# Softmax denominators of an attention layer: all adds on VectorE instead of shared with Pool

**Profile.** How to read it: one execution, slowest core, us unless ns; L and a number is a source line. 1 busy time by engine, 2 the same in 40 slices (tenths; PEclk the granted TensorE clock), 3 DMA queues, 4 the chain that set the end, 5 groups by cost and what they waited for, 6 DMA issues and landing times.

```text
span 1592.7 us, 18498 instructions; the slowest of 8 cores (1588.7 to 1592.7 us)
## 1 busy us (share of the span) xinstructions
PE 1490.4 (94%) x6848; PEld 663.8 (42%) x6848; DVE 683.3 (43%) x690; ACT 426.6 (27%) x475; POOL 364.3 (23%) x315
## 2 busy tenths in 40 slices
PE   5899988888888889999999999999999999999997
PEld 2344333333333334554444444444444444444443
DVE  0244999999999963530310301302203103013047
ACT  0012766666676720451011010010010010110122
POOL 7001555554454540046010010100100100100000
PEclk9999999999999989999999999999999999999998
DMA  9940234110101197056266093191380570840613
GB/s 158 158 69 27 41 54 67 27 27 14 27 14 41 53 196 122 1 92 105 42 106 106 0 144 68 18 166 29 52 147 14 88 124 0 128 84 1 105 53 159
DMA packets 42391, 116.60 MB, mean 73 GB/s; under 512 B 4032, under 2 KB 16320, under 8 KB 41152
## 3 DMA queue, kind: packets, MB, share of 16 engines
q0 software_dynamic: 38128, 96.48, 38.8%
q1 hardware_dynamic: 4176, 18.94, 3.3%
HBM read 203.49 MB, written 8.39 MB: 133 GB/s over the span
## 4 chain that ended last, share of the span: by engine, by line
PE 72%; DVE 16%; issue 5%; ACT 2%; DMA 2%; POOL 1%; DVEq 0%; ACTq 0%; POOLq 0%
PE ps L316 25%; PE ps L300 24%; PE ps L252 7%; DVE accD L448 4%; PE ps L287 3%; DVE rb L415 3%; DVE qr L418 3%; PE ps L144 3%; PE ps L148 3%; PE ps L202 3%; PE ps L187 2%; DMA wks<-wk 2%; PE ps L226 2%; ACT P L336 2%; DVE rb L416 1%
## 5 line engine op out<-in xcount | busy, mean ns | idle before, releaser
L513 DVE TENSOR_TENSOR r<-r,ps 128x1024 f32<-128x1024 f32 x128 | 156.1, 1220 | 692.9 <-PE ps L316 692.9
L316 PE MATMUL ps<-w1s,dg 128*128 128x512 bf16 x2048 | 444.3, 379 | 1.1 <-DVE r L513 0.9
L300 PE MATMUL ps<-x1T,w0s 128*128 128x512 bf16 x1792 | 387.9, 379 | 0.0
L316 PEld LDWEIGHTS ps<-w1s,dg 128*128 128x128 bf16 x2048 | 199.8, 98 | 244.3 <-issue 3.9
L336 ACT ACTIVATE P<-ps 128x1024 bf16<-128x1024 f32 x256 | 260.9, 1022 | 148.7 <-PE ps L202 114.1
L300 PEld LDWEIGHTS ps<-x1T,w0s 128*128 128x128 bf16 x1792 | 175.2, 98 | 211.6
L382 ACT ACTIVATE dg<-ps,b0fm 128x1024 bf16<-128x1024 f32 x56 | 62.3, 1113 | 711.6 <-PE ps L300 711.6
L226 PE MATMUL ps<-P,kv 128*128 128x512 bf16 x512 | 156.3, 388 | 52.6 <-DVE att L459 51.5
L202 PE MATMUL ps<-qr,kv 128*128 128x512 bf16 x512 | 155.7, 387 | 13.9 <-DVE qr L418 12.2
L448 DVE TENSOR_TENSOR accD<-accD,P 128x1024 f32<-128x1024 f32 x96 | 154.9, 1614 | 8.9 <-ACT P L336 2.4
L187 PE MATMUL ps<-xq,wqs 128*128 128x512 bf16 x512 | 153.1, 386 | 0.0
(11 more groups left out here) (63 smaller groups left out, 920.9 us busy)
## 6 DMA issues: line engine op xcount, KB each, us to landing
w0s<-w POOLq DMA_DIRECT2D x64, 512.0 KB, 14.6
w1s<-w POOLq DMA_DIRECT2D x64, 512.0 KB, 18.1
wqs<-wq POOLq DMA_DIRECT2D x16, 512.0 KB, 5.2
r<-xn SPq DMA_DIRECT2D x8, 1024.0 KB, 7.7
out<-r SPq DMA_DIRECT2D x16, 512.0 KB, 2.9
xo<-xT POOLq DMA_DIRECT2D x8, 512.0 KB, 54.0
woA<-wo POOLq DMA_DIRECT2D x16, 256.0 KB, 6.1
woB<-wo POOLq DMA_DIRECT2D x8, 512.0 KB, 15.3
```

Of the source, the lines that this page charges most:

```text
L300: mm = T.matmul(bank(2 * (c % 2) + hq), w0s[c][:, dc, :], x1T[:, dc, hq * B:(hq + 1) * B], start=dc == 0, stop=dc == DC - 1)
L316: mm = T.matmul(bank(4 + 2 * dh + nb), dg[c][:, t * 128:(t + 1) * 128], w1s[c][:, o:o + B], start=c == 0, stop=c == NCK - 1)
L513: DV.tensor_add(half, half, PT[2 + dh].ap()).then_inc(f2_add, 1)
```

**Old kernel.**

| | before |
|---|---|
| median time | 1595.98 us |
| the profiled execution | 1594.22 us, span of its slowest core 1592.7 us |
| busy over the span: TensorE, VectorE, ScalarE, Pool | 94%, 43%, 27%, 23% |
| mean granted TensorE clock, 8 cores | 0.984 to 0.991 of full speed |
| VectorE, 300 to 400 us (attention) | busy 95.20 us |
| VectorE, 600 to 680 us (output projection) | busy 36.66 us |
| Pool tensor adds, 260 to 640 us | 72, means 2150 to 2255 ns |

**Reference program.**

```python
x = _layernorm(x + attention(x, W_q, W_k, W_v, W_o))
x = _layernorm(x + ffn(x, W0, bias0, W1, bias1))     # gelu, 2048 -> 8192 -> 2048
# attention:
Qr, Kr = _apply_rope(Q), _apply_rope(K_rep)
scores = jnp.einsum('bhqd,bhkd->bhqk', Qr, Kr) / HEAD_DIM ** 0.5
weights = jax.nn.softmax(scores, axis=-1)
out = jnp.einsum('bhqk,bhkd->bhqd', weights, V_rep)
```

**Modification.** VectorE makes all seven adds of a unit: P0 + P1, then P2 to P7 one after the other into accD. The last one (P7) writes its 1024 columns in bf16 into one of two sum tiles, and the two matmuls with ones take the halves of that tile, so there is no fold. Pool's three tensor operations a unit are gone; it issues the same transfers, its trigger in a unit being the first exponential instead of the fourth and sixth. ScalarE waits for the VectorE add that frees each tile.

```diff
...
     wks = at("wks", [128, DC, GW], BF16, 64)
     wvs = at("wvs", [128, DC, GW], BF16, 80)
     P = [at(f"P{i}", [128, 2 * B], BF16, 64 + 2 * i) for i in range(8)]
-    accD, accP = at("accD", [128, 2 * B], F32, 80), at("accP", [128, 2 * B], F32, 84)
-    foldD = [at(f"foldD{i}", [128, B], BF16, 88 + i) for i in range(2)]
-    foldP = [at(f"foldP{i}", [128, B], BF16, 90 + i) for i in range(2)]
+    accD = at("accD", [128, 2 * B], F32, 80)
+    sumD = [at(f"sumD{i}", [128, 2 * B], BF16, 88 + 2 * i) for i in range(2)]
     kv = at("kv", [128, G, 2, S], BF16, 96)
     wqs = [at(f"wqs{i}", [128, DC, 128], BF16, 128 + 4 * i) for i in range(3)]
     ct, st_ = at("ct", [128, S], BF16, 140), at("st", [128, S], BF16, 144)
...
     v_mm, v_cp, k_mm = sem("v_mm"), sem("v_cp"), sem("k_mm")
     r_cp, rope = sem("r_cp"), sem("rope")
     q_mm, st_mm, expd, av_mm = sem("q_mm"), sem("st_mm"), sem("expd"), sem("av_mm")
-    dadd, padd, dfold, pfold = sem("dadd"), sem("padd"), sem("dfold"), sem("pfold")
+    dadd = sem("dadd")
     den_mm, lnd_s, rden_s, norm = sem("den_mm"), sem("lnd_s"), sem("rden_s"), sem("norm")
     wo_mm, r_add, ln_st, ln_mv = sem("wo_mm"), sem("r_add"), sem("ln_st"), sem("ln_mv")
     a_ln, a_rstd, ln_nm, x_bf = sem("a_ln"), sem("a_rstd"), sem("ln_nm"), sem("x_bf")
...
         def den(u):
             e.wait_ge(r_cp, min(16 + u + 3, 16 + NU))
             o = bank(6 + u % 2)
-            e.wait_ge(dfold, u + 1)
-            T.matmul(o, ones.ap(), foldD[u % 2].ap(), start=True, stop=False)
-            e.wait_ge(pfold, u + 1)
-            T.matmul(o, ones.ap(), foldP[u % 2].ap(), start=False, stop=True).then_inc(den_mm, 1)
+            e.wait_ge(dadd, 7 * u + 7)
+            T.matmul(o, ones.ap(), sumD[u % 2][:, 0:B], start=True, stop=False)
+            T.matmul(o, ones.ap(), sumD[u % 2][:, B:2 * B], start=False, stop=True).then_inc(den_mm, 1)
 
         e.wait_ge(consts, 2)
         qk(0)
...
                 e.wait_ge(st_mm, i + 1)
                 if u:
                     e.wait_ge(av_mm, i - 7)
-                    if t in (1, 3, 5):
-                        e.wait_ge(padd, 2 * (u - 1) + 1 + t // 5)
-                    else:
-                        e.wait_ge(dadd, 4 * (u - 1) + {0: 1, 2: 1, 4: 2, 6: 3, 7: 4}[t])
+                    e.wait_ge(dadd, 7 * (u - 1) + max(t, 1))
                 SC.activation(P[t].ap(), PT[t % 2].ap(), AF.Exp, scale=SCALE).then_inc(expd, 1)
                 if u and t == 5:
                     den_ln(e, u - 1)
...
 
         def add(u, n, a, b, need):
             e.wait_ge(expd, need)
-            if n:
-                e.wait_ge(dadd, 4 * u + n)
-            elif u:
-                e.wait_ge(dfold, u)
-            DV.tensor_add(accD.ap(), a, b).then_inc(dadd, 1)
-
-        def fold(u):
-            e.wait_ge(dadd, 4 * (u + 1))
-            if u >= 2:
+            if u or n:
+                e.wait_ge(dadd, 7 * u + n)
+            if n == 6 and u >= 2:
                 e.wait_ge(den_mm, u - 1)
-            DV.tensor_add(foldD[u % 2].ap(), accD[:, 0:B], accD[:, B:2 * B]).then_inc(dfold, 1)
+            DV.tensor_add(sumD[u % 2].ap() if n == 6 else accD.ap(), a, b).then_inc(dadd, 1)
 
         def normalise(u):
             e.wait_ge(rden_s, u + 1)
...
         rope_q(0)
         for u in range(NU):
             if u:
-                add(u - 1, 3, accD.ap(), P[7].ap(), 8 * u)
-                fold(u - 1)
+                add(u - 1, 6, accD.ap(), P[7].ap(), 8 * u)
             if u + 1 < NU:
                 rope_q(u + 1)
-            add(u, 0, P[0].ap(), P[2].ap(), 8 * u + 3)
-            add(u, 1, accD.ap(), P[4].ap(), 8 * u + 5)
-            add(u, 2, accD.ap(), P[6].ap(), 8 * u + 7)
+            add(u, 0, P[0].ap(), P[1].ap(), 8 * u + 2)
+            for t in range(2, 7):
+                add(u, t - 1, accD.ap(), P[t].ap(), 8 * u + t + 1)
             if u:
                 normalise(u - 1)
-        add(NU - 1, 3, accD.ap(), P[7].ap(), 8 * NU)
-        fold(NU - 1)
+        add(NU - 1, 6, accD.ap(), P[7].ap(), 8 * NU)
         normalise(NU - 1)
 
         def stats(k, t, col):
...
         for h in range(3):
             GP.dma_start(out=wqs[h].ap(), in_=wq[h]).then_inc(d_wq[h], 16)
         for u in range(NU):
-            e.wait_ge(expd, 8 * u + 4)
-            if u:
-                e.wait_ge(pfold, u)
-            GP.tensor_add(accP.ap(), P[1].ap(), P[3].ap()).then_inc(padd, 1)
-            e.wait_ge(expd, 8 * u + 6)
-            e.wait_ge(padd, 2 * u + 1)
-            GP.tensor_add(accP.ap(), accP.ap(), P[5].ap()).then_inc(padd, 1)
-            e.wait_ge(padd, 2 * u + 2)
-            if u >= 2:
-                e.wait_ge(den_mm, u - 1)
-            GP.tensor_add(foldP[u % 2].ap(), accP[:, 0:B], accP[:, B:2 * B]).then_inc(pfold, 1)
+            e.wait_ge(expd, 8 * u + 1)
             h = u // 2
             if u % 2 == 0 and h + 3 < H:
                 e.wait_ge(q_mm, u + 2)
...
             if 1 <= t < 5:
                 e.wait_ge(av_mm, 8 * (24 + 2 * t))
             if t == 5:
-                e.wait_ge(dfold, NU)
-                e.wait_ge(pfold, NU)
+                e.wait_ge(dadd, 7 * NU)
             SY.dma_start(out=r[t].ap(), in_=xn[t * 128:(t + 1) * 128, :]).then_inc(d_r[t], 16)
         e.wait_ge(wo_mm, 2 * NT)
         SY.dma_start(out=b1b.ap(), in_=b1f.partition_broadcast(128)).then_inc(d_b1, 16)
```

**Forecast.** VectorE was taken to set the attention stage's pace: a unit falls from 13.4 to 12.5 us, 0.9 us 32 times is 29 us, less 3 us for Pool's DMA issues, so 26 us and 1570 us, range 1552 to 1590.

**Effect.** Run time went down by 2.7%.

| | before | after |
|---|---|---|
| median time | 1595.74 us | 1553.54 us |
| ratio, 95% interval | | 0.9734 [0.9712, 0.9756] |
| span of the profiled execution's slowest core | 1592.7 us | 1550.4 us |
| normalise of the first and of the last unit starts | 173.9, 587.2 us | 172.0, 544.4 us |
| mean time of a unit (their distance over 31) | 13.33 us | 12.01 us |

The kernel is 2.7% faster. Of the four runs of each kernel one fell in the chip's slower state (1805.81 and 1784.36 us); the medians are of all four, the ratio is of the fast ones alone. The output projection starts 41.7 us earlier and the span is 42.3 us shorter, so the difference is made by the end of the attention stage and nothing of it is given back behind it.

A forecast was written before the change was run, and what follows sets the result against it.

The forecast's parts named there:

- the mechanism: Attention stage: Pool's tensor adds hold VectorE back, about 3.9 us a unit.
- the likelier forecast of a change within 2%: Whole kernel: the time stays within 2% of before, chance 0.58, against 0.36 for faster by over 2%.
- The stalls: VectorE in an attention unit: time lost while Pool's tensor adds hold it back, about 3.9 us a unit.
- The rotation's last operation, said to end with Pool's add: VectorE's rotation: its last operation took 2.18 us, begun 0.21 us after a Pool add and ending with it.
- A unit after the change: VectorE in an attention unit: 11.6 us of unstalled operations, 12.5 us with about 0.07 us between the 13.
- The 3 us taken off for Pool's transfers: Attention stage: 3 us taken off the 29 us gain because Pool's DMA issues may still collide.
- the 13.4 that the forecast started from: VectorE before the change: 82 instructions in 100 us, 11 a unit, so about 13.4 us a unit.
- TensorE at 11.4 us a unit: Attention stage: TensorE stays below VectorE's 12.5 us, at 84.81 us busy over 7.45 units.
- The way to end slower: Attention stage: stalls come from the adds or DMA issues, adding 4.1 us a unit, 131 in all; chance 0.06 for slower.

**Why the prediction was right.**

The kernel became 42 us (2.7%) faster, from 1595.7 to 1553.5 us, where 26 us were forecast, 1570 us with a range from 1552 to 1590. The direction and the mechanism were right. The measured time lies only 1.5 us inside the low end of the range, and the likelier forecast of a change within 2% was not what came.

**The cause.** Before the change, VectorE sets the pace of the attention stage (busy 95.20 of 100 us), and an operation of VectorE with two inputs in SBUF that comes behind one of Pool's tensor operations is held until that one has ended. In each of the 32 attention units this cost VectorE 4.5 us, and the change takes it away. Giving Pool's three operations back to the changed kernel, on scratch data that no compute engine waits for, cost 140 us (1693.6 us), 4.4 us a unit; three Pool memsets a unit, which read nothing, cost nothing (1553.3 us); and in the kernel before, with Pool's operations cut to 8 columns (which leaves most of three tiles out of the sum) but all instructions and waits kept, the time fell by 87 us to 1508.6 us. So it is Pool's reading of SBUF that holds VectorE back, and neither a wait through Pool nor a busy Pool. The prediction named Pool's adds as the cause, but not what in them it is.

The Trainium skill states this in "SBUF — State Buffer", section "Who interferes with whom": a VectorE instruction with two SBUF inputs contends with a GpSimd (Pool) instruction that reads SBUF, not with one that only writes it. The same page of the Trainium skill says in the section "SBUF: two separate sides" that whichever of the two starts first has their shared pair of ports for the whole instruction. The traces agree: the adds' mean went from 1225 to 1932 ns beside Pool's adds and stayed at 1225 beside its memsets, and where a Pool add met both kinds of operation, a copy out of PSUM kept its 0.68 us, while the product behind it, with both inputs in SBUF, took 1.55 us instead of 0.43 and ended 0.28 us after Pool's add.

**The sum, a unit at a time.** The stalls taken away are 4.5 us (the trace of before), the fold 0.8 us (with the fold put back alone the kernel took 1578.4 us, 24.9 us over 32 units). The three added adds cost 3 x 1.33 us with the gaps between them, 4.0 us. That leaves 1.3 us; 1.32 was measured (42.2 us over 32). So most of the stall that went was spent on the three adds: moving the adds and keeping the fold would have brought 17 of the 42 us, and dropping the fold brought the other 25.

**The stalls** were put at about 3.9 us a unit; the trace of before has 4.5, and Pool's operations put back cost 4.4. The reading was right and a little short; the forecast does not use this figure, since it adds up a unit without stalls. The rotation's last operation, said to end with Pool's add, ended 0.27 us after it (409.25 and 408.98 us), as one that waited and then ran does.

**A unit after the change** was put at 12.5 us: 11.6 us of operations, laid end to end, and 0.9 us between them, at about 0.07 us for each of 13. This is the term that was mis-sized. The operations are 11.6 us as forecast, but a unit takes 12.01 us, because operations overlap: in the timeline of the kernel after four of the 13 start nearly 0.1 us before the one ahead has ended (the normalise of 0.68 us that starts at 414.10 us is followed by an add at 414.70), about 0.35 us a unit in all, which leaves about 0.8 us for the gaps. The prediction put the overlap at nothing, though its own rows show one such overlap (the add at 409.18 us starts 0.07 us before the rotation's last operation ends).

**From 1570 to 1553.5 us.** The 0.5 us a unit make 16 us. The 3 us taken off for Pool's transfers were not needed: between 160 and 530 us, while Pool issued its transfers, no operation of the rotation took over 0.43 us and no add over 1.23. Against this, a unit before the change takes 13.33 us and not the 13.4 that the forecast started from, 2 us in all.

**TensorE at 11.4 us a unit** was read from its busy time, which is longer than what it needs: in the run with Pool's operations cut to 8 columns, where it set the pace, it took 10.66 us a unit (at a granted clock of 1.00, against 0.98 before). It changed nothing here, since VectorE needs 12.01.

**The way to end slower** (stalls that come from the adds themselves or from Pool's transfers, 1727 us) did not come: with Pool's arithmetic gone and its transfers still issued, an add takes 1225 ns.

**What to carry to other kernels.**

Where VectorE sets the pace, look for one operation with very different durations on equal shapes, and lay the other engine's timeline beside it: in this kernel, work given to Pool was not free, because it read SBUF while VectorE had two inputs there. Count such work by what it takes from VectorE (here 4.4 us a unit for three operations, against about 4 us for the three adds that replaced them on VectorE), and try it by giving Pool scratch work that nobody waits for. Memsets and transfer issues on Pool did no harm here.

**What the runs showed of the hardware.**

The hold works in the other direction too, and then it is Pool's duration that grows. In the kernel with 8 columns, VectorE's line and Pool's line of the timeline:

```profile
315.94 1.22 DVE L448 TENSOR_TENSOR accD<-P,P 128x1024 f32<-128x1024 bf16 x1
```

```profile
316.00 1.22 POOL L542 TENSOR_TENSOR accP<-P,P 128x8 f32<-128x8 bf16 x1 [6.74 <-ACT P L336]
318.59 0.19 POOL L545 TENSOR_TENSOR accP<-accP,P 128x8 f32<-128x8 f32 x1 [1.37 <-ACT P L336]
```

A Pool operation on 8 columns, which takes 0.19 us with no VectorE operation beside it (the one at 318.59 us), took 1.22 when VectorE's add had started 0.06 us ahead of it, and both ended within 0.06 us of each other. So the duration of a Pool operation can hold waiting time too: in the kernel before, Pool's fold took 1.26 us at the least and 2.34 in the median. In the pairs shown here the engine that came second is the one that paid.
